# Unread matrix products ahead of two stages, with row numbers and a function table loaded early

**Trace summary.** How to read it: one execution, slowest core, us unless ns; L and a number is a source line. 1 busy time by engine, 2 the same in 40 slices (tenths; PEclk the granted TensorE clock), 3 DMA queues, 4 the chain that set the end, 5 groups by cost and what they waited for, 6 DMA issues and landing times.

```text
span 392.9 us, 11514 instructions
## 1 busy us (share of the span) xinstructions
PE 301.3 (77%) x3353; PEld 263.3 (67%) x3353; DVE 278.0 (71%) x1493; ACT 215.0 (55%) x573; POOL 184.1 (47%) x189
## 2 busy tenths in 40 slices
PE   0896979799898998353106999999999999974920
PEld 0896947567676777252006999999999999962300
DVE  2897799878999898877601666666666666640894
ACT  1221255667988785321004787777777777740452
POOL 3003750067147576667760455555555455550541
PEclk9999998878989897655555999999999999995985
DMA  6999910325435111111312222222222222107623
GB/s 217 425 388 422 403 47 4 88 63 164 124 91 169 37 53 51 41 42 63 97 48 55 59 69 70 69 68 64 70 73 67 63 77 69 51 17 253 201 81 107
DMA packets 35829, 45.38 MB, mean 116 GB/s; under 512 B 6029, under 2 KB 29745, under 8 KB 33856
## 3 DMA queue, kind: packets, MB, share of 16 engines
q1 hardware_dynamic: 30432, 34.11, 26.3%
q0 software_dynamic: 5344, 10.60, 8.5%
HBM read 33.50 MB, written 11.65 MB: 115 GB/s over the span
## 4 chain that ended last, share of the span: by engine, by line
PE 39%; POOL 18%; issue 12%; DVE 5%; DMA 3%; ACT 2%; DVEq 0%; SPq 0%; POOLq 0%; ACTq 0%
PE bank L1226 17%; POOL routed L390 16%; PE pscore L1235 16%; PE bank L1218 2%; PE pscore L1257 2%; ACT xnT L559 1%; POOL hsel L379 1%; DMA arena<-pairs 1%; POOL rstd L374 1%; DVE gateT L1016 1%; DVE stats L646 1%; DMA routed<-xrow,pos 1%; DVE lnT L1011 1%; DMA pairs<-yslot,dest 1%; PE pscore L1150 1%
## 5 line engine op out<-in xcount | busy, mean ns | idle before, releaser
L404 POOL DMA_INDIRECT pairs<-yslot,dest x71 | 73.4, 1034 | 76.0 <-DVE dest L987 72.5
L538 ACT ACTIVATE hid<-bank,w_now 128x128 f32<-128x128 f32 x284 | 81.2, 369 | 30.5 <-PE bank L1226 30.5
L390 POOL DMA_INDIRECT routed<-xrow,pos x64 | 64.9, 1015 | 39.5 <-DVE pos L754 21.9
L1226 PE MATMUL bank<-xT,w_now 128*128 128x128 f32 x568 | 78.6, 283 | 0.5 <-ACT xT L530 0.5
L1235 PE MATMUL pscore<-arena,hid 128*128 x568 | 76.0, 277 | 0.4 <-ACT hid L538 0.4
L1226 PEld LDWEIGHTS bank<-xT,w_now 128*128 128x128 f32 x568 | 70.8, 196 | 2.6 <-issue 1.1
L1235 PEld LDWEIGHTS pscore<-arena,hid 128*128 128x128 f32 x568 | 70.0, 194 | 0.6 <-issue 0.6
L379 POOL DMA_INDIRECT hsel<-x,index x32 | 30.9, 967 | 64.5 <-DVE index L641 55.4
L971 DVE COPY w_now<-arena 128x516 f32 x71 | 30.5, 430 | 32.1 <-issue 25.6
L530 ACT ACTIVATE xT<-bank,lnb,lng 128x128 f32<-128x128 f32 x71 | 33.2, 467 | 29.5 <-PE bank L1218 29.5
L610 DVE CUSTOM_DVE_ANT_0 arena<-arena,tokw 128x128 f32<-128x128 f32 x192 | 41.3, 286 | 8.6 <-DMA tokw<-L_tok_W 4.6
(11 more groups left out here) (160 smaller groups left out, 543.3 us busy)
## 6 DMA issues: line engine op xcount, KB each, us to landing
arena<-x SPq DMA_DIRECT2D x15, 1024.0 KB, 14.0
xin<-routed SPq DMA_DIRECT2D x71, 65.5 KB, 1.8
arena<-L_ffn_W SPq DMA_DIRECT2D x16, 256.0 KB
arena<-pairs SPq DMA_DIRECT2D x8, 512.0 KB, 7.5
out<-gateT SPq DMA_DIRECT2D x8, 256.0 KB, 2.3
pairs<-yslot,dest POOLq DMA_INDIRECT x71
routed<-xrow,pos POOLq DMA_INDIRECT x64, 2.4
arena<-x SPq DMA_DIRECT2D x1, 768.0 KB, 5.6
```

The lines of the kernel that those rows point to most:

```text
L390: nc.gpsimd.indirect_dma_start(out=routed, out_offset=bass.IndirectOffsetOnAxis(ap=pos[:, g % ROWBUF, n:n + 1], axis=0), in_=xrow[:, g % R ...
L404: nc.gpsimd.indirect_dma_start(out=pairs, out_offset=bass.IndirectOffsetOnAxis(ap=dest[:, u:u + 1], axis=0), in_=yslot[:, u, :], in_offset ...
L538: nc.scalar.activation(hid[:, u % 2, c, :], bank[2 + u % 2][:, c * P:(c + 1) * P], ACT.Gelu_apprx_tanh, bias=w1_now[:, u % 2, HID + c:HID ...
L1226: last = pe.matmul(bank[2 + n % 2][:, c * P:(c + 1) * P], w1_now[:, n % 2, c * P:(c + 1) * P], xT[:, n % 2, :], start=True, stop=True)
```

**Starting point.**

- time, median of 3 runs (lowest to highest): 394.35 us (390.37 to 398.28)
- the profiled execution's own time: 394.68 us
- its span, first to last instruction: 392.9 us
- TensorE busy, matmul: 301.3 us (77%)
- VectorE busy: 278.0 us (71%)
- ScalarE busy: 215.0 us (55%)
- GpSimd busy: 184.1 us (47%)
- mean granted TensorE clock: 0.867 of full speed

**Task.**

```python
h = select_top16_of_each_block_of_128(x, tok_W, tok_b)      # (128, 32, 128)
h = h + retention(layernorm(h), W_Q, W_K, W_V, W_G, W_O, gn_weight, gn_bias)

def ffn(x):                                                 # on layernorm(h)
    xn = layer_norm(x, ln_g, ln_b)
    top_p, top_i = top_k(softmax(xn @ Wg), 2)
    conf = top_p / top_p.sum(-1, keepdims=True)
    o = gelu(xn @ W1[e] + b1[e]) @ W2[e] + b2[e]            # for the two experts chosen
    return layer_norm(x + (o * conf).sum(over the two), out_g, out_b)

out = h + ffn(layernorm(h))
```

**Patch.** Four `keep_warm` products of 128 x 512 are put on TensorE before the first slot, and five before the last stage; nobody reads them. The first four wait for a marker that GpSimd writes before the sixth scatter of the last group. SyncE reads the row numbers of the first eight slots from the table before it waits for the scatters. ScalarE runs one gelu on a column that nobody reads, before the slots.

```diff
+LATE = 5
@@ SyncE
             sp.wait_ge(s_tabT, 1)
+
+            def row_of(s):
+                return sp.value_load(table[0:1, ds(s, 1)], min_val=0, max_val=E * REGION)
+
+            first_rows = [row_of(s) for s in range(XB)]
             for buf in range(ROWBUF):
                 sp.wait_ge(s_scat[buf], 16 * 2 * GT * len(range(buf, G, ROWBUF)))
@@
                 s = i * XB + u
-                row = sp.value_load(table[0:1, ds(s, 1)], min_val=0, max_val=E * REGION)
+                row = first_rows[s] if isinstance(s, int) and s < XB else row_of(s)
@@ GpSimd, scatter(g)
                         n = choice * GT + t
+                        if g == G - 1 and n == LATE:
+                            nc.gpsimd.memset(mark[:, :], 0.0).then_inc(s_late, 1)
                         nc.gpsimd.indirect_dma_start(
@@ ScalarE
             for s in STEPS:
                 step(s)
+            nc.scalar.activation(warm[:, :], tokcol[:, :], ACT.Gelu_apprx_tanh)
+
             def xT_out(n, u):
@@ TensorE
+            def keep_warm(count):
+
+                for _ in range(count):
+                    pe.matmul(ps_r[:, :], ident, lnT[:, :], start=True, stop=True)
+
+            pe.wait_ge(s_late, 1)
+            keep_warm(4)
             turn_slot(0)
             turn_slot(1)
             expert = expert_of(0)
@@
+            pe.wait_ge(s_xTc, SLOTS)
+            keep_warm(5)
             for g in range(G):
                 pe.wait_ge(s_load[g], 16)
```

More of the change, by code:

```diff
@@ L253, in program @@
         s_scat = [sem(f"s_scattered{i}") for i in range(ROWBUF)]
-        s_vzero = sem("s_vzero")
+        s_vzero, s_late = sem("s_vzero"), sem("s_late")
+        mark, warm = sb("mark", [P, 1]), sb("warm", [P, 1])
         s_zrow, s_pad, s_ztile = sem("s_zero_rows"), sem("s_padded"), sem("s_zero_tile")
```

**Effect.** Faster: a run takes 0.58% less time than it did.

The kernel takes 391.97 us (median of 20 runs, 388.42 to 395.76) against 394.43 us before (20 runs, 390.37 to 398.49): 2.46 us less, a ratio of 0.9942 with a 95% interval of 0.9917 to 0.9966. The profiled execution took 391.54 us, with a span of 389.7 us and a mean granted clock of 0.888.

A forecast was written before the change was run, and what follows sets the result against it. TensorE at half clock was taken to set the pace where the change acts. 394.35 - 2.5 (slots) - 2.2 (last stage), 0.3 gained for 0.3 lost, is 389.7; a little held back: 390.0 us, 386.0 to 394.0 in 8 of 10 cases.

The forecast's parts named there:

- the kernel gets faster by about 1%, less than 2%: Whole kernel: 390.0 us forecast from 394.35; chance of ending within 2% put at 0.90, faster by over 2% at 0.08.
- row numbers ahead save 0.3 us: Before the slots: row numbers loaded ahead take about 0.3 us off the first read.
- the clock at the slots' start is worth 2.5 us: First slots: six microseconds of dense work at half clock run at full clock; 2.5 us taken of 3 us.
- the last stage gains 2.2 us: Last stage: six to twelve first products at full speed give 2.5 to 5 us; 2.2 us taken because of the loads.
- may lose the clock there: Before each stage: TensorE idles again and may lose the clock, so a little of the gain is held back.
- loads of 0.5 MB bound the last stage's gain: Last stage: loads of 0.5 MB at 292 GB/s arrive only every 1.8 us, so 2.2 us is taken.
- the marker on GpSimd costs 0.3 us: Scatters before the slots: the marker on GpSimd, on the chain, costs about the 0.3 us that row numbers ahead gain.
- the function table, loaded ahead, keeps 0.4 us: Second slot: ScalarE's 1.28 us table load would show some 0.4 us behind a faster product; loading it ahead avoids that.

**Why the prediction was right in its direction and put the gain too high.**

All traces together, in us. The column without has the kernels that lack the change's part ahead of that stretch, the column with those that have it. A slot is 128 rows of one expert; W1 and W2 are its two products. The last row counts eight repeats of the last stage inside one execution, four with no and four with five unread products ahead, and leaves out all stages with eight.

| stretch | without | with | difference of the means |
|---|---|---|---|
| start of the last scatter into `routed` to first W1 product | 7.35, 7.19, 7.24 | 6.00, 5.91, 5.99, 6.00, 6.05 | 1.27 |
| first W1 product to the last slot's first W2 product | 139.61, 138.55, 137.21, 138.59 | 137.24, 137.24, 137.94, 138.18 | 0.84 |
| of that, to the fifth slot's first W1 product | 9.61, 8.56, 8.65, 8.78 | 7.61, 7.62, 7.66, 8.54 | 1.04 |
| last stage's first product to third group's statistics | 7.85, 7.37, 8.50, 7.82, 7.66, 8.06, 7.91, 7.30 | 5.59, 6.80, 7.12, 7.27, 7.21, 6.40, 8.26 | 0.86 |

The differences of the first, second and last row add to 3.0 us; the runs gave 2.46, with an interval that reaches from about 1.3 to 3.3. **The main single cause of the measured 2.46 us is the row numbers read ahead: 1.27 us, in every trace, whatever the clock.** The unread products come to 0.84 and 0.86 us at their two places on average, because they hold the clock only in some executions. Whole runs of the two kernels that differ by them don't show their part: with the row numbers and the function table loaded ahead and no unread product, the kernel took 393.47 us, with the whole change, on the same chip, 394.09.

- *That the kernel gets faster by about 1%, less than 2%.* Right; the time lay inside the range. It came out at 0.6%, and by other shares than forecast.
- *That row numbers ahead save 0.3 us.* Right in mechanism and about four times too small. With the row numbers and the function table loaded ahead alone, the kernel took 393.47 us against 395.81 us. I priced only the one register load on the way of the first read, and that too low (the first read went out 0.77 us sooner behind the last scatter), and missed that the first W1 product also waits for the second read: reads went out every 1.01 us with a register load between them and every 0.50 us without, which took another 0.6 us off.
- *That the clock at the slots' start is worth 2.5 us.* The mechanism is right: with the clock at 1.00 from the first slot, the first W1 product to the fifth slot's took 7.61 to 7.66 us, against 9.61 us in the trace of before. Mis-sized is what the term took for granted, that the kernel before always spends so long at half clock. In that trace the clock rose 6.0 us after the first W1 product; in three other executions with no unread products there it rose 3.3 to 3.9 us after it, and the stretch took 8.56 to 8.78 us, so a hold is worth some 1.0 us against them. With more products ahead the clock fell all the same as the first rows were turned (0.50 from 214 to 216 us), and the stretch took 8.54 us. From the fifth slot on the traces differ for other reasons: 129.62 to 130.28 us in seven, and 128.56 in the kernel with the repeated last stage, whose 137.21 us therefore say nothing against the clock at the start; what made it shorter there stays open.
- *That the last stage gains 2.2 us.* The first trace of the change shows just that: 5.59 us for 7.85. The step that failed is that the five products hold the clock until the data come. They end about 3 us before it, and in four of seven samples the clock fell, between 1.3 us before and 1.0 us after the stage's first product, so that the gain was 0.86 us on average. With the five products alone the stretch took 7.12 us and the kernel 395.15 us against 395.81, with a ratio of 1.0021 (0.9978 to 1.0064). With the stage repeated in one execution, five products saved 0.44 us and eight, which leave less than 1 us of idle time, 1.75 us. The prediction named this as the way to lose ("may lose the clock there") and held back 0.3 us for it, where it should have held back more than 1. The Trainium skill, "TensorE: Matmul & The Clock Gate", Part 1, says that the clock gate's rhythm runs freely and does not start anew with a kernel, so that one kernel shows different numbers of slow products. The traces are in line with that: with the same five products ahead of the same stage in one execution, the clock fell 1.3 us before the first product (8.26 us), with it (7.27), 1.0 us after it (7.21), and not at all (6.40).
- *That loads of 0.5 MB bound the last stage's gain.* Right: at a clock of 1.00 the second execution of the change waited 1.07 us for the third group's load and took 6.80 us. And what is gained up to there stays, as forecast: from the third group's statistics to the end of the span are 26.4 to 26.5 us in all seven traces that end there.
- *That the marker on GpSimd costs 0.3 us.* Wrong: a scatter follows the one before it every 1.27 us with the 0.12 us marker between them as without, since it fits in the 0.30 us that GpSimd leaves anyway.
- *That the function table, loaded ahead, keeps 0.4 us.* Not tried by itself. By an estimate from the trace after it would have cost nothing there: the second slot's activation ended at 211.92, a load of 1.28 us from there ends at 213.20, and the first gelu began at 213.22. The Trainium skill, "ScalarE: Activation LUTs", section "What ACT_TABLE_LOAD costs", has 1283 ns for the load and about 1380 ns more for a drain. The trace agrees on the load with 1.28 us and shows no wait for a drain: in the trace after, the load ended at 185.01 us and the gelu behind it began at 185.03.
- *What hid the first trace's 6 us.* The first pair compared an execution of before that was long at half clock with one of the change in which the clock held at both places, and the untouched stages ahead were 2.8 us longer in the second. There the two traces run together up to the pipeline's fifth group (its first 32x64 products at 111.08 and 111.24 us); then TensorE stopped for 1.55 us in the second and went on at half clock for longer, and the sixth group's products began at 123.23 and 126.43 us. Such a stop, of 1.55 to 2.20 us, stands in five of the eight traces, among them two of kernels with nothing added on the way there, and the table was written at 190.71 to 194.91 us in them, against 188.08 to 190.82 in the other three. The three executions with the longest stops (2.08 to 2.20 us) took 3.2 to 4.2 us more than their kernels' medians. So it comes and goes with the execution; that the change makes it no more frequent is not shown.

What stays open is how the 1.7 us of the two groups of products divide between them in whole runs. The kernel with the slots' part alone (row numbers, function table and the first four products) measured 394.26 us, 1.55 us under before, with a ratio of 0.9997 whose interval spans 0.4% to either side.

**What to carry to other kernels.**

A stretch at half clock in one trace is one draw: before pricing it, ask how the clock came to rise there, and read the same stretch in a second trace, or repeat the stage inside one kernel, which gave twelve samples in one execution, where whole runs scatter by 8 us. Unread products have to last until the data come: ahead of the last stage they held the clock in all five samples where they ended less than 1 us before the data, and in three of seven where they ended 3 us before (in one execution 1.75 us gained with eight, 0.44 us with five). Ahead of the slots lasting wasn't enough in the one trace that tried: they ended 0.8 us before the first rows, and the clock fell in the sparse work behind them. The kernel with more products at both places took 4.5 us less than before, but which place gave that isn't shown. Register loads between the issues of a first burst of reads are cheap to move, and worth counting for each read that the first product waits for, not once.

**What was not expected of the hardware.**

- The clock can fall after work has begun again. In one repeat of the last stage with five unread products ahead, it was 1.00 through the idle time and the stage's first 0.95 us, and fell with TensorE busy all the time:
```profile
632.05:633.00 0.95, 0.95 (x2) 0.48 (x3) 0.00 (x0) 0.00 (x0) 0.00 (x0) 1.00 0.98 329
633.00:634.00 1.00, 1.00 (x3) 0.47 (x2) 0.00 (x0) 0.00 (x0) 0.00 (x0) 0.54 1.01 308
```
- A read issued with its row number already in a register leaves SyncE's queue every 0.50 us (eight in 4.00 us), with a register load ahead of each every 1.01 us (eight in 8.08 us).
- TensorE stopped for 1.55 us inside a run of equal products with nothing to wait for but its own issue, in the first trace of the change. The trace of before shows no such gap at that place, and the clock after it was 0.50 from 116 to 120 us, where before had 0.61 and then 1.00. In each of the five traces with such a stop a 16 KB read of instructions landed 1.4 to 1.5 us before TensorE went on (at 113.17 us here); that TensorE waited for it isn't shown. Its timeline:
```profile
112.69 0.40 PE L1082 MATMUL pscore<-qeo,kT 32*32 32x64 f32 x17
114.64 0.63 PE L1082 MATMUL pscore<-qeo,kT 32*32 32x64 f32 x11 [1.55 <-issue]
```
